# A four-layer graph network on one core: the second sort spread over 168 units, one comparison for both one-hots of a unit, a row of its own for blank slots, and the degree one-hots on ScalarE

**Profiler page.** The page is one execution under the profiler, slowest core; times in us unless marked ns, Lnnn a source line. Parts: engine busy times, 40 slices in busy tenths (PEclk is TensorE's granted clock), DMA queues, the critical chain, the costliest instruction groups (busy, mean ns, idle before and its releaser), DMA issues.

```text
span 6051.9 us, 105157 instructions
## 1 busy us (share of the span) xinstructions
PE 4152.3 (69%) x20572; PEld 2882.6 (48%) x20573; DVE 4181.5 (69%) x13881; ACT 2167.6 (36%) x6376; POOL 3650.6 (60%) x3670
## 2 busy tenths in 40 slices
PE   4765576677846666776377776777767777777774
PEld 2225565555535454444254444555545555555552
DVE  8998776887765555333566656777767777777766
ACT  1027797333322222000011111455524555245552
POOL 3755575888747773777357770477705777067760
PEclk7775565778878887666599997999989999899998
DMA  6125577556666664333345551466615666156660
GB/s 201 18 76 160 160 212 174 135 139 151 149 113 182 183 182 94 105 105 105 49 108 131 131 123 25 121 182 180 174 35 149 183 181 166 27 173 181 181 145 21
DMA packets 630862, 803.00 MB, mean 133 GB/s; under 512 B 314165, under 2 KB 469160, under 8 KB 630725
## 3 DMA queue, kind: packets, MB, share of 16 engines
q0 software_dynamic: 172672, 419.96, 28.4%
q1 hardware_dynamic: 393260, 294.45, 16.8%
q10 hardware_dynamic: 64792, 87.10, 5.2%
HBM read 638.15 MB, written 160.78 MB: 132 GB/s over the span
## 4 chain that ended last, share of the span: by engine, by line
DVE 33%; issue 21%; POOL 15%; DMA 10%; PE 10%; DVEq 7%; ACT 3%; SPq 0%; ACTq 0%; POOLq 0%
POOL gat L662 15%; DMA gat<-rows,DIDX 7%; DVE msg L1507 5%; DVE small L1499 5%; PE ps L1636 4%; DVEq L355 4%; DVE wide L1183 4%; PE ps L1582 3%; ACT small L854 2%; DVE KEEP L1075 1%; DMA gat<-spill 1%; DVE oh L1173 1%; DVE KEEP L1073 1%; DVE oh L1090 1%; DMA turned_of<-msg 1%
## 5 line engine op out<-in xcount | busy, mean ns | idle before, releaser
L662 POOL DMA_INDIRECT gat<-rows,DIDX x2640 | 2514.8, 953 | 1675.7 <-issue 718.2
L1102 DVE TENSOR_TENSOR ACC<-ps,ACC 125x256 f32 (+2 forms) x1540 | 636.1, 413 | 834.9 <-PE ps L1636 551.5
L1636 PE MATMUL ps<-msg,ohw 128*125 128x258 f32 (+1 forms) x3520 | 1009.4, 412 | 11.7 <-ACT ohw L844 9.1
L1636 PE MATMUL ps<-gat,oh 128*125 128x256 f32 x1760 | 705.4, 542 | 401.7 <-DMA gat<-rows,DIDX 285.4
L1636 PEld LDWEIGHTS ps<-gat,oh 128*125 128x125 f32 x1760 | 417.1, 262 | 613.0 <-issue 305.8
L1636 PEld LDWEIGHTS ps<-msg,ohw 128*125 128x125 f32 x3520 | 639.6, 202 | 95.7 <-ACT ohw L844 13.8
L1770 PE MATMUL ps<-BT,DH 125*128 x1320 | 367.4, 278 | 452.0 <-DVE msg L1507 311.5
L781 ACT ACTIVATE msg<-oh,gat 128x125 f32<-128x125 f32 x1760 | 523.8, 385 | 323.3 <-DMA gat<-rows_h,SIDX 188.7
L1655 PE MATMUL ps<-IDENT,msg 128*125 128x128 f32 x1760 | 420.0, 414 | 254.9 <-DVE MX L1190 178.8
L639 POOL DMA_INDIRECT by_dst<-BT x400 | 503.6, 1259 | 139.5 <-issue 120.7
L662 POOL DMA_INDIRECT gat<-rows_h,SIDX x440 | 418.3, 951 | 275.7 <-ACT msg L781 113.4
(11 more groups left out here) (281 smaller groups left out, 6894.3 us busy)
## 6 DMA issues: line engine op xcount, KB each, us to landing
DH<-turned_of SPq DMA_DIRECT2D x660, 192.0 KB, 2.8
spill<-gat SPq DMA_DIRECT2D x220, 260.0 KB, 2.9
gat<-spill ACTq DMA_DIRECT2D x220, 260.0 KB
gat<-rows,DIDX POOLq DMA_INDIRECT x2640
turned_of<-msg SPq DMA_DIRECT2D x220, 192.0 KB, 2.4
by_dst<-msg SPq DMA_DIRECT2D x20, 792.0 KB, 16.7
ohT<-by_dst SPq DMA_DIRECT2D x220, 64.0 KB
BT<-in_edge_attr SPq DMA_DIRECT2D x50, 250.0 KB
```

Of the source, the lines that this page charges most:

```text
L662: pool.indirect_dma_start(gat[:, r, g, 0:width], None, table, bass.IndirectOffsetOnAxis(ap=index[:, v * G + g:v * G + g + 1], axis=0)).the ...
L1102: dve.tensor_tensor(A[:, bass.ds(t * aw, width)], psum[6 + r % 2][0:P, 0:width], A[:, bass.ds(t * aw, width)], ALU.add).then_inc(acc_done, 1)
L1636: ins = pe.matmul(psum[6 + r % 2][0:P, 0:width], lhs(g), rhs(g), start=(g == 0), stop=(g == G - 1))
```

**Starting point.**

- time, median of 3: 6050.07 us (6045.31 to 6052.88)
- the profiled execution's own time: 6054.53 us
- span of the profiled execution: 6051.9 us
- TensorE busy, weight load busy: 4152.3 us (69%), 2882.6 us (48%)
- VectorE busy: 4181.5 us (69%)
- ScalarE busy: 2167.6 us (36%)
- GpSimd busy: 3650.6 us (60%)

**Computes.**

```python
def _L0_gnn_ref(x, W, a_l, a_r, row, col):          # row = src, col = dst
    h = (x @ W).reshape(n, 4, 64)
    h_l = (a_l * h).sum(-1); h_r = (a_r * h).sum(-1)
    e = h_l[row] + h_r[col]
    e = jnp.where(e > 0, e, 0.2 * e)
    m = jax.ops.segment_max(e, row, num_segments=n)
    ex = jnp.exp(e - m[row])
    denom = jax.ops.segment_sum(ex, row, num_segments=n)
    msg = (ex / (denom[row] + 1e-16))[:, :, None] * h[col]
    return jax.ops.segment_sum(msg, row, num_segments=n).reshape(n, 256)

def _gcn_conv(x, W, b, src, dst, ew, n_nodes):      # self loops are added to src, dst, ew
    deg = jax.ops.segment_sum(ew2, dst2, num_segments=n_nodes)
    dinv = jnp.where(deg > 0, jax.lax.rsqrt(jnp.maximum(deg, 1e-30)), 0.0)
    norm = dinv[src2] * ew2 * dinv[dst2]
    return jax.ops.segment_sum((x @ W)[src2] * norm[:, None], dst2, num_segments=n_nodes) + b
...
x = x + _L0_gnn_ref(h, L0_gnn_W, L0_gnn_a_l, L0_gnn_a_r, src, dst)
# then two gcn_conv, a layer with edge features and batch norm, and a three-step edge network
```

**Modification.**

- The steps of the second sort are put into 168 written-out units instead of 80: one mask, scan or placing per unit where there were two, the five reductions five units apart, two thresholds per unit.
- Both one-hots of a unit come from one TENSOR_TENSOR of 128x250 whose iota operand lies in PSUM, in place of two TENSOR_SCALAR of 128x125. In the maxima stage the factor -BIG moves into ScalarE's `scale`.
- Blank slots point at a new row N of `rows_h`, zeros and -BIG, in place of row 0; the TENSOR_SCALAR that clipped the scores at 0 is left out.
- The degrees' own one-hots (`deg_own`) are made on ScalarE as Relu(1 - Abs(iota - local)): 20 activations of 125 columns in four turns and one Relu of 2,500 columns in a fifth, in place of one TENSOR_TENSOR of 125x2500 on VectorE. The products of the degrees come four units later; ScalarE's written-out part grows from 8 to 128 units, TensorE's from 128 to 136.

```diff
+SHEAD = 168
-    rows_h = nc.dram_tensor("rows_h", (N, AW), F32, kind="Internal").ap()
+    rows_h = nc.dram_tensor("rows_h", (N + 1, AW), F32, kind="Internal").ap()
...
 # ScalarE, maxima stage
                         ins = act.activation(cand[:, r % 2, h, g, :], oh[:, r, g, 0:P], ACT.Identity,
-                                             bias=gat[:, r, g, D + h:D + h + 1])
+                                             bias=gat[:, r, g, D + h:D + h + 1], scale=-BIG)
...
 # ScalarE, attention stage, between the copy of ohw and the reload
+                c, at = ((v - 4) // 6, (v - 4) % 6) if isinstance(v, int) and 4 <= v < AHEAD else (EC // CJ, 0)
+                if c < EC // CJ and at < 4:
+                    if c == 0 and at == 0:
+                        act.wait_ge(minus_ready, 1)
+                    if at == 0:
+                        wait_past(act, deg_taken, c - 1)
+                    for j in range(at * CJ // 4, (at + 1) * CJ // 4):
+                        ins = act.activation(deg_own[:, c % 2, j, :], IOTA[0:P, 0:P], ACT.Abs,
+                                             bias=minus_local[:, c * CJ + j:c * CJ + j + 1])
+                    ins.then_inc(own_apart, 1)
+                elif c < EC // CJ and at == 4:
+                    act.wait_ge(own_apart, 4 * (c + 1))
+                    act.activation(deg_own[:, c % 2, :, :], deg_own[:, c % 2, :, :], ACT.Relu, bias=ONES[0:P, 0:1],
+                                   scale=-1.0).then_inc(own_made, 1)
-            turns(act, UNITS, OHS, OHS, 4, attend)
+            turns(act, UNITS, OHS, AHEAD, 4, attend)
...
 # VectorE, maxima stage (sort_beside)
-                if 2 <= v < 2 + T:
+                elif 2 <= v < 2 + 2 * T:      # mask at even, scan at odd units
-                if v == 36:
+                elif v == 64:
                     find_bases(1)
-                if 38 <= v < 38 + T:
+                elif 66 <= v < 66 + 2 * T:    # mask at even, placing at odd units
-                if 64 <= v < 69:
+                elif v in (118, 123, 128, 133, 138):
-                elif 71 <= v < 79:
-                    pass_thresholds(1 + (v - 71) * 3, 4 + (v - 71) * 3)
+                elif 146 <= v < 158:
+                    pass_thresholds(1 + (v - 146) * 2, 3 + (v - 146) * 2)
...
+            def hot_pair(dest, counting, v, op):
+                return dve.tensor_tensor(dest, counting.unsqueeze(1).broadcast_to([128, G, P]),
+                                         LOC[:, bass.ds(v * G, G)].unsqueeze(2).broadcast_to([128, G, P]), op)
             def maxima(v, r, on):
                 if on(0):
-                    for g in range(G):
-                        ins = dve.tensor_scalar(oh[:, r, g, 0:P], IOTA[:, 0:P], LOC[:, bass.ds(v * G + g, 1)],
-                                                -BIG, ALU.not_equal, ALU.mult)
-                    ins.then_inc(max_oh, 1)
-                if isinstance(v, int) and v < MHEAD:
+                    hot_pair(oh[:, r, :, 0:P], psum[0][:, 0:P], v, ALU.not_equal).then_inc(max_oh, 1)
+                if isinstance(v, int) and v < SHEAD:
...
 # VectorE, attention stage
             def degrees(c, second):
-                if not second:
-                    wait_past(dve, deg_taken, c - 1)
-                    dve.tensor_tensor(deg_own[:, o, :, :], IOTA[0:P, 0:P].unsqueeze(1).broadcast_to([P, CJ, P]),
-                                      psum[4][0:P, cols].unsqueeze(2).broadcast_to([P, CJ, P]), ALU.is_equal)
...
-                    one_hot(ohb, SH, 1, v, r).then_inc(oh_ready, 1)
+                    hot_pair(ohb[:, r, :, :], psum[4][:, 0:P], v, ALU.is_equal).then_inc(oh_ready, 1)
...
-                    lowered = cu.mark(dve.tensor_tensor(e, e, hs[:, :, HEADS:], ALU.subtract))
+                    dve.tensor_tensor(e, e, hs[:, :, HEADS:], ALU.subtract).then_inc(scores, 1)
-                if on(3):
-                    cu.await_(lowered)
-                    dve.tensor_scalar(e, e, 0.0, None, ALU.min).then_inc(scores, 1)
```

More of the change, by code:

```diff
@@ L250, in build @@
         hot_row = KEEP[:, 2000:2000 + PR * 128].bitcast(F16).rearrange("p (r k n) -> p r k n", r=PR, k=2)
+        pad_row = ACC[0:1, 15 * EC + BLOCKS // 2:15 * EC + BLOCKS // 2 + AW]
         IOTAH = ACC[:, 15 * EC:15 * EC + BLOCKS // 2].bitcast(F16)
+        minus_local = Y[:, 9 * EC:10 * EC]
         VAL = SH[:, BLOCKS:2 * BLOCKS]
@@ L276, in build @@
         pairs_blank = sem("pairs_blank")
+        pad_out = sem("pad_out")
         placed = sem("placed")
@@ L286, in build @@
         hots_made = sem("hots_made")
+        own_apart = sem("own_apart")
+        own_made = sem("own_made")
+        minus_ready = sem("minus_ready")
         chain_a = sem("chain_a")
@@ L507, in _ @@
             load(raw["dst"], dst.rearrange("(p j) -> p j", p=P), edges_in)
-            sp.wait_ge(blanked, 3)
+            sp.wait_ge(blanked, 5)
             load(by_src.rearrange("(p b) c -> p (b c)", p=128), LOC, pairs_blank)
+            load(rows_h[N:N + 1, :], pad_row, pad_out)
             load(weight_in, edge_weight.rearrange("(p j) -> p j", p=P), inputs_in)
@@ L669, in _ @@
             await_folds(pool)
+            pool.wait_ge(pad_out, 16)
             gather("max", rows_h, AW, SIDX)
@@ L870, in _ @@
             dve.memset(SH[:, :], 0.0).then_inc(blanked, 1)
-            dve.wait_ge(blanked, 2)
+            dve.memset(pad_row[:, 0:D], 0.0).then_inc(blanked, 1)
+            dve.memset(pad_row[:, D:AW], -BIG).then_inc(blanked, 1)
+            dve.wait_ge(blanked, 4)
             dve.memset(flat[:, 0:22 * REC].rearrange("p (j c) -> p j c", c=REC)[:, :, 0], -1.0).then_inc(blanked, 1)
@@ L926, in find_bases @@
                 dve.wait_ge(prefixed, which + 1)
-                total, below = psum[0][:, 0:T], psum[1][0:P, 0:T]
+                total, below = psum[1][:, 0:T], psum[1][0:P, 64:64 + T]
                 link(dve.tensor_scalar(units_i[:, :], total, float(CAP - 1), None, ALU.add))
@@ L957, in _ @@
             link(dve.tensor_scalar(value, local_src, 1.0, 4096.0, ALU.add, ALU.mult))
-            link(dve.tensor_tensor(value, value, key_of["dst"], ALU.add))
+            link(dve.scalar_tensor_tensor(value, value, -float(N), key_of["dst"], ALU.add, ALU.add))
             for half in halves:
@@ L1112, in _ @@
             dve.wait_ge(lists_in["src"], 16)
-            link(dve.tensor_tensor(VAL, VAL, LOC, ALU.add))
+            link(dve.scalar_tensor_tensor(VAL, VAL, float(N), LOC, ALU.add, ALU.add))
             link(dve.tensor_copy(SIDX[:, :], VAL))
@@ L1122, in mask_in_psum, with scan_masked, place_masked @@
                 return ca.mark(dve.tensor_scalar(psum[6 + t % 2][0:P, 0:EC], bucket, IOTA[0:P, t:t + 1], None, ALU.is_equal))
+            def scan_masked(t, masked):
+                ca.await_(masked)
+                return dve.tensor_tensor_scan(half_of(t)[1], ones_row, psum[6 + t % 2][0:P, 0:EC], 0.0, ALU.mult, ALU.add)
+            def place_masked(t, masked):
+                ca.await_(masked)
+                prefix = half_of(t)[1]
+                return dve.scalar_tensor_tensor(prefix, prefix, base[:, t:t + 1], psum[6 + t % 2][0:P, 0:EC],
+                                                ALU.add, ALU.mult)
             def sort_beside(v, masked):
@@ L1127, in sort_beside @@
                     find_tiles("dst")
-                if 2 <= v < 2 + T:
[L1129 to L1132, removed]
+                elif 2 <= v < 2 + 2 * T:
+                    t, second = (v - 2) // 2, (v - 2) % 2
+                    if not second:
+                        return mask_in_psum(t)
+                    ins = scan_masked(t, masked)
                     if t == T - 1:
                         link(ins)
-                        count_tiles()
-                if v == 36:
+                elif v == 53:
+                    count_tiles()
+                elif v == 64:
                     find_bases(1)
-                if 38 <= v < 38 + T:
[L1139 to L1143, removed]
+                elif 66 <= v < 66 + 2 * T:
+                    t, second = (v - 66) // 2, (v - 66) % 2
+                    if not second:
+                        return mask_in_psum(t)
+                    ins = place_masked(t, masked)
                     if t == T - 1:
                         link(ins)
[L1146 to L1149, removed]
-                if 64 <= v < 69:
-                    i = v - 64
+                elif v in (118, 123, 128, 133, 138):
+                    i = (v - 118) // 5
                     prefix = KEEP[:, i * 5 * EC:(i + 1) * 5 * EC] if i < 3 else ACC[:, (i - 3) * 5 * EC:(i - 2) * 5 * EC]
@@ L1155, in sort_beside @@
                         link(dve.tensor_tensor(rank, rank, adjust, ALU.add))
-                elif v == 69:
+                elif v == 142:
                     find_places("dst")
-                elif v == 70:
+                elif v == 144:
                     link(dve.memset(tile_f[:, :], 0.0))
-                elif 71 <= v < 79:
```

(53 more changed lines are left out.)

**Estimate beforehand.** VectorE's sort was taken to bind the first 79 maxima units, above ScalarE's floor of 2.50 us, and VectorE to be relieved in the attention stage. Sum: 6050 - 70 - 30 = 5950 us, range 5912 to 5995 us.

**Effect.** The edit saved 0.63% of the run time.

The changed kernel takes 6009.11 us (median of 4 runs, 6008.02 to 6020.38) against 6050.63 us before (median of 4): ratio 0.9937, 95% interval 0.992 to 0.9954. That is 41.5 us, where 100 us were forecast. The profiled span falls from 6051.9 to 6005.9 us, by 46.0 us; that is a little more than the times say, as the profiled execution of the kernel before took 6054.53 us, 3.9 us above its median.

| last or first start, us | before | after | gained so far |
|---|---|---|---|
| last candidate of the maxima stage (ScalarE) | 1052.0 | 1037.9 | 14.1 |
| last weighing of the attention stage (VectorE) | 1661.1 | 1598.5 | 62.6 |
| last issue of GpSimd's scatter | 1685.0 | 1672.9 | |
| first gather of the next layer | 1746.5 | 1687.4 | 59.1 |
| end | 6051.9 | 6005.9 | 46.0 |

What follows compares the result with a forecast made beforehand.

Steps and rivals of the forecast that it cites:

- Faster, and both stages reach the end: Whole kernel: faster by over 0.2% with chance 0.94; gains of maxima and attention stages both reach the end.
- 70 us from spreading the sort: Maxima stage: sort work spread over 168 units shrinks the first 79 units by 96 us, about 70 us kept.
- ScalarE as the floor of 2.50 us: Maxima stage: ScalarE, 94% busy in the steady part, lets no unit go below 2.50 us.
- 30 us in the attention stage: Attention stage: 25 us from VectorE's lighter units with degrees plus 5 us from the shorter chain of scores.
- the fear built on them: Attention stage: ScalarE's added 1.4 us per unit leaves it nearly full, delaying exponentials and reloads; 25 of 44 us kept.
- a shorter chain: Attention stage: the shorter chain of scores gives 5 us.
- The slack of 60 us before the next layer: Before the next layer's gathers: GpSimd idled 60 us waiting for VectorE, and that slack covers the attention stage's 30 us.
- Nothing later changes: Behind the two stages, to the end of the kernel: no change in time.

**Why the direction was right and the size was wrong.**

The measured gain is 41.5 us of 6050.6 (ratio 0.9937). Its main cause is VectorE's lighter work in the attention stage (the second pass over the 220 units of edges, which weighs and sums the rows), from which the degrees' one-hots and the clipping of the scores were taken: that stage became 48.5 us shorter. With the degrees' one-hots put back on VectorE it took 17.6 us longer, with the clipping put back 25.5 us longer; together 43.1 of the 48.5 us. These shares are rough: with nothing but the sort spread in the kernel before, the same stage was already 10 us shorter, for a reason that stays open. And at the end of the kernel the two put-backs moved the ratio by only 7 and 4 us, inside the intervals, so the cause is shown for the stage, and its way to the end is read from the traces.

**Faster, and both stages reach the end: right.** The maxima stage (the first pass over the units, which finds each node's maximum score) ended 14.1 us earlier, the attention stage 62.6 us earlier in all, and the end came 46.0 us earlier in the trace.

**70 us from spreading the sort: wrong, and this is the miss.** The step that failed took VectorE's busy time in the steady part of the maxima stage, 1.84 us of a 2.50 us unit, as all that it needed, and the other 0.66 us as room for sort steps. It was no room for steps issued where the change puts them, ahead of VectorE's two reductions. Of 73.7 us of idle in the 280 us of that part, 66.9 us stand before the maximum that needs these reductions, and none is put down to another engine. A sort step ahead of the reductions then lengthens VectorE's turn (its time from one unit to the next) in whichever unit it stands, and moving it to another unit saves nothing. With the spread alone put into the kernel before, the stage ended 3.6 us earlier. With the same sort steps issued between the reductions and the wait for them, in the changed kernel, a turn of the placing fell from 2.84 to 2.53 us, the stage ended 48.9 us earlier and the ratio to before went from 0.9937 to 0.9848, 54 us. The stage was then 63.0 us shorter than in the kernel before, near the 70 us forecast. So the room was there in part, but only between the reductions and the maximum: the idle time before a maximum fell from 0.68 to 0.38 us, and the rest of it stayed. The Trainium skill's page VectorE: DVE Perf Modes, "The DRAIN you can't avoid", finds a semaphore behind each of eight copies free. The 0.58 to 0.61 us of idle before a maximum and these 54 us say otherwise for a short instruction that needs what a long one has just written, and the measurement decides.

**ScalarE as the floor of 2.50 us: right in the number, but not what held the sorted units.** ScalarE was 94% busy in the steady part, and VectorE waited for nobody there either. After the sort was spread a unit took 3.00 us with ScalarE busy 80%. Only with the sort steps between the reductions and the wait did sorted units come down to 2.49 us, with ScalarE 95% busy.

**The paired comparison was left out of the sum.** It is worth a little: with two comparisons per unit again in the maxima stage, that stage ended 7.4 us later. Together with the 3.6 us of the spread that makes 11.0 of the stage's 14.1 us.

**30 us in the attention stage: right way, too small.** The prices were right (Relu 2.37 us measured against 2.4, one Abs 0.31 against 0.29), the fear built on them was not: ScalarE was 80% busy in that part and the units with degrees still fell from 2.87 to 2.60 us, 32 us over 120 units where 25 were kept. The looped units behind them fell from 2.50 to 2.29 us, 19 us over 92 units, where 5 us were allowed for a shorter chain. That is the term that was mis-sized. VectorE has less to do in these units as well, without the clipping (0.18 us) and with one comparison (0.41 us in place of 0.48), and with the clipping put back the stage took 25.5 us longer.

**The slack of 60 us before the next layer covers it: nearly.** GpSimd's scatter of the records became the gate: its list landed at 1686.7 us, and the first gather went out at 1687.4 us, 3.5 us later than the 85.4 us behind the last weighing would have it. Any more speed in the attention stage alone would have been lost there; time out of the maxima stage is not, as the scatter starts with it.

**Nothing later changes: wrong by 13 us.** From the first gather to the end the trace has 4318.5 us instead of 4305.4. The first 50 us of gathers held 27 issues in place of 40; the load of the second part of the list, which had landed before the first gather, now ran beside them. With that load on ScalarE's queue there were 37 issues and 4302.9 us, but the time, ratio 0.9932, did not tell it from the change. The profiled execution of that kernel was the fastest of four, 9.1 us under the median. That the load takes these 13 us is argued from the traces and not shown by the timing.

**What to carry to other kernels.**

Before work is moved into an engine's idle time, read what ends that idle time: a wait for the engine's own last instruction is part of its turn, and an engine that hardly waits for another may set the pace at 77% busy. Work gains there only if it is issued between the instruction that writes the result and the wait for it; here about half of the idle time could be filled so. And when a stage is shortened, look at what ran beside it: here a scatter and a list load, which had been hidden, moved onto the path.

**What the runs showed of the hardware.**

- A 125x4 maximum behind two reductions of 125x512 that it depends on started 0.58 to 0.61 us after they were done. With an independent instruction of 0.62 us between them, 0.31 to 0.35 us of idle were left.
- One TENSOR_TENSOR of 128x250 with an operand in PSUM was busy 0.41 us, two TENSOR_SCALAR of 128x125 about 0.49 us, in float32 and with a bfloat16 result alike (0.41 and 0.48 us).
- TensorE's granted clock rose from 0.53 to 0.65 over the same 492 us when nothing but the order of VectorE's instructions changed; TensorE transposed 185 units there instead of 164.
